# Scaling only the second pick on ScalarE, a slot sooner, and one chunk of one-hots in two slots instead of two in one

### What is the reference?

```python
xn = _layernorm(x)
x = x + _L0_attn_ref(xn, ...) + _L0_ffn_ref(xn, ...)     # linear attention; 8 gated experts, top 2
xn = _layernorm(x)
x = x + _L1_attn_ref(xn, ...) + _L1_ffn_ref(xn, ...)     # minGRU; 8 experts with GELU, top 2

# in each of the two expert layers
top_v, top_i = jax.lax.top_k(gate_scores, 2)
gate_probs = jax.nn.softmax(top_v, axis=-1)
out = gate_probs[..., 0:1] * expert_out[first pick] + gate_probs[..., 1:2] * expert_out[second pick]
```

### Which lines change?

ScalarE now scales only the second pick's results, in the slot before the one in which VectorE adds that group. VectorE multiplies the first pick with its weight and adds it to x in one fused instruction for each of a group's four tiles, as it already did in the last part, and waits for ScalarE only before it adds the second pick. In the boundary of the first layer two of the four additions move by a slot (slots 4 and 5 become 5 and 6), and the first statistics from slot 6 to 7. For the third list VectorE makes three chunks of one-hots instead of two; ScalarE makes the one that is left in two halves, in the two slots after the one in which it made two chunks.

```diff
-ACT_HOT = (3, CHUNKS, 2, CHUNKS)
+ACT_HOT = (3, CHUNKS, 3, CHUNKS)
-      1: dict(add=(4, 5, 7, 8), moments=(6, 9), ...
+      1: dict(add=(5, 6, 7, 8), moments=(7, 9), ...

 # ScalarE
-            def one_hot(s, k):
+            def one_hot(s, k, halves=(0, 1)):
                 hot, pick = one_hots(s)
                 act.wait_ge(low_ready, s + 1)
-                for i in range(k * PIECE, (k + 1) * PIECE):
+                for i in range(k * PIECE + halves[0] * PIECE // 2, k * PIECE + (halves[-1] + 1) * PIECE // 2):
                     ins = fn(hot[:, i * P:(i + 1) * P], lane[:], ACT.Abs, bias=low[:, i:i + 1], scale=-1.0)
-                ins.then_inc(hot_far, 1)
+                ins.then_inc(hot_far, len(halves))
+                if halves[-1] == 0:
+                    return
                 mine = hot[:, k * PIECE * P:(k + 1) * PIECE * P]
-                act.wait_ge(hot_far, k - ACT_HOT[s] + 1 + hots_before(s))
+                act.wait_ge(hot_far, 2 * (k - ACT_HOT[s] + 1 + hots_before(s)))
                 fn(mine, mine, ACT.Relu, bias=ones[:, 0:1], scale=-1.0).then_inc(hot_built, 1)

 # ScalarE, boundary(s, b)
-                    if b == at["add"][k]:
+                    if b == at["add"][k] - 1:
                         scale_results(a, k)
-                if b == at["build"]:
-                    for k in range(ACT_HOT[s + 1], CHUNKS):
-                        one_hot(s + 1, k)
+                for k in range(ACT_HOT[s + 1], CHUNKS):
+                    for half in range(2):
+                        if b == at["build"] + 1 + half:
+                            one_hot(s + 1, k, (half,))

 # ScalarE, scale_results(s, k)
-                for p in range(2 if s < NS - 1 else 1):
-                    to = result(s * HG + k, 1 - p)
-                    for j in range(TPS):
-                        at = (1 - p) * HT + k * TPS + j
-                        ins = fn(to[:, j * D:(j + 1) * D], ..., ACT.Identity, scale=wgt[s % 2][:, at:at + 1])
+                to = result(s * HG + k, 1)
+                for j in range(TPS):
+                    at = HT + k * TPS + j
+                    ins = fn(to[:, j * D:(j + 1) * D], ..., ACT.Identity, scale=wgt[s % 2][:, at:at + 1])
                 ins.then_inc(scaled, 1)

 # ScalarE, ffn(s)
-                    if s == NS - 1 and b in RESULTS_ADD_AT:
-                        scale_results(NS - 2, RESULTS_ADD_AT.index(b))
+                    if s == NS - 1 and b + 1 in RESULTS_ADD_AT:
+                        scale_results(NS - 2, RESULTS_ADD_AT.index(b + 1))

 # VectorE, add_results(s, k)
                 c.wait()
+                xk = group(x, g)
+                for j in range(TPS):
+                    xt, at = x[:, (g * TPS + j) * D:(g * TPS + j + 1) * D], k * TPS + j
+                    c.add(v.scalar_tensor_tensor(out=xt, in0=result(r, 0)[:, j * D:(j + 1) * D], scalar=wgt[s % 2][:, at:at + 1],
+                                                 in1=xt, op0=ALU.mult, op1=ALU.add))
+                c.wait()
                 dve.wait_ge(scaled, r + 1)
-                c.wait()
-                xk = group(x, g)
-                if s < NS - 1:
-                    c.link(v.tensor_tensor(out=xk, in0=xk, in1=group(result(r, 0), 0), op=ALU.add))
-                else:
-                    for j in range(TPS):
-                        ...                                   # the fused instructions, as above
-                    c.wait()
                 v.tensor_tensor(out=xk, in0=xk, in1=group(result(r, 1), 0), op=ALU.add).then_inc(y_added, 1)
```

More of the change, by code:

```diff
@@ L75 @@
 AT = {0: dict(scaled=-1, pace=6, ranks=2, gap=3, ranked=3, build=6, building={7: 2, 8: 2, 9: 2, 10: 2}, chunks=(8, 9, 10, 11), experts=11, listed=12),
-      1: dict(add=(4, 5, 7, 8), moments=(6, 9), scales=(10, 11, 12), mine=(13, 13, 14, 14), theirs=(13, 13, 14, 14), store=(15, 16, 16, 17),
+      1: dict(add=(5, 6, 7, 8), moments=(7, 9), scales=(10, 11, 12), mine=(13, 13, 14, 14), theirs=(13, 13, 14, 14), store=(15, 16, 16, 17),
               xT=(14, 14, 15, 15), xT_evict=(15, 15, 16, 16), proj=(15, 16, 17, 18), proj_evict=(16, 17, 18, 19),
@@ L1124, in scale_results @@
                     act.wait_ge(y_last[k], 32)
-                for p in range(2 if s < NS - 1 else 1):
-                    to = result(s * HG + k, 1 - p)
-                    for j in range(TPS):
-                        at = (1 - p) * HT + k * TPS + j
-                        ins = fn(to[:, j * D:(j + 1) * D], to[:, j * D:(j + 1) * D], ACT.Identity, scale=wgt[s % 2][:, at:at + 1])
+                to = result(s * HG + k, 1)
+                for j in range(TPS):
+                    at = HT + k * TPS + j
+                    ins = fn(to[:, j * D:(j + 1) * D], to[:, j * D:(j + 1) * D], ACT.Identity, scale=wgt[s % 2][:, at:at + 1])
                 ins.then_inc(scaled, 1)
@@ L1660, in add_results @@
                 c.wait()
-                dve.wait_ge(scaled, r + 1)
-                c.wait()
-                xk = group(x, g)
-                if s < NS - 1:
-                    c.link(v.tensor_tensor(out=xk, in0=xk, in1=group(result(r, 0), 0), op=ALU.add))
-                else:
-                    for j in range(TPS):
-                        xt, at = x[:, (g * TPS + j) * D:(g * TPS + j + 1) * D], k * TPS + j
-                        c.add(v.scalar_tensor_tensor(out=xt, in0=result(r, 0)[:, j * D:(j + 1) * D], scalar=wgt[s % 2][:, at:at + 1],
-                                                     in1=xt, op0=ALU.mult, op1=ALU.add))
-                    c.wait()
+                xk = group(x, g)
[4 more added lines that the diff above has]
+                c.wait()
+                dve.wait_ge(scaled, r + 1)
                 v.tensor_tensor(out=xk, in0=xk, in1=group(result(r, 1), 0), op=ALU.add).then_inc(y_added, 1)
```

### What did one profiled run look like?

The page is one execution under the profiler, slowest core; times in us unless marked ns, Lnnn a source line. Parts: engine busy times, 40 slices in busy tenths (PEclk is TensorE's granted clock), DMA queues, the critical chain, the costliest instruction groups (busy, mean ns, idle before and its releaser), DMA issues. The chain is left out here.

```text
span 729.3 us, 14441 instructions
## 1 busy us (share of the span) xinstructions
PE 598.0 (82%) x4076; PEld 500.6 (69%) x4076; DVE 490.4 (67%) x1151; ACT 312.0 (43%) x813; POOL 374.4 (51%) x363
## 2 busy tenths in 40 slices
PE   1978878799899999988995986759888796599990
PEld 1756766688788887778985864448876574378880
DVE  5775799789988899996465774484667245353223
ACT  3433445322222224454646555626333475544432
POOL 5415335576666666635551373335564563257760
PEclk9959999899999999999998997889899998799995
DMA  7517444343344334634962353125443271155525
GB/s 206 196 33 263 122 116 130 88 138 109 109 118 131 114 111 157 202 114 140 363 218 72 108 192 111 49 82 157 120 149 103 76 248 60 48 166 167 163 67 180
DMA packets 49850, 100.19 MB, mean 137 GB/s; under 512 B 9129, under 2 KB 18641, under 8 KB 49649
## 3 DMA queue, kind: packets, MB, share of 16 engines
q1 hardware_dynamic: 38304, 78.72, 34.6%
q0 software_dynamic: 9536, 19.55, 8.5%
q10 hardware_dynamic: 1936, 1.01, 0.5%
HBM read 83.19 MB, written 16.06 MB: 136 GB/s over the span
## 5 line engine op out<-in xcount | busy, mean ns | idle before, releaser
L582 POOL DMA_INDIRECT results<-fsc,rows x149 | 153.6, 1031 | 256.9 <-ACT fsc L1070 241.5
L574 POOL DMA_INDIRECT fsc<-sorted_tokens,tokens x149 | 150.9, 1013 | 66.6 <-issue 42.7
L834 PE MATMUL ps<-fsc,wsb 128*128 128x128 f32 x1192 | 164.2, 282 | 0.3 <-issue 0.2
L834 PEld LDWEIGHTS ps<-fsc,wsb 128*128 128x128 f32 x1192 | 148.8, 196 | 9.6 <-issue 6.7
L1763 DVE TENSOR_TENSOR fsc<-ps,b1T 128x512 f32<-128x512 f32 x78 | 53.7, 688 | 97.7 <-PE ps L834 92.9
L1080 ACT ACTIVATE fsc<-fsc 128x512 f32<-128x512 f32 x78 | 49.1, 630 | 136.4 <-DVE fsc L1763 136.4
L857 PE MATMUL ps<-big,fsc 128*128 x624 | 88.9, 287 | 21.9 <-ACT fsc L1080 16.2
L857 PEld LDWEIGHTS ps<-big,fsc 128*128 128x128 f32 x624 | 78.4, 197 | 27.7 <-issue 27.4
L841 PE MATMUL ps<-fsc,wsb 128*128 128x128 f32 x568 | 77.1, 279 | 10.9 <-DVE fsc L1758 10.9
L1062 ACT ACTIVATE fsc<-ps 128x128 f32<-128x128 f32 x149 | 40.6, 272 | 97.5 <-PE ps L813 97.3
L1758 DVE TENSOR_TENSOR fsc<-ps,fsc 128x512 f32<-128x512 f32 x71 | 49.0, 690 | 45.0 <-PE ps L841 36.1
(11 more groups left out here) (267 smaller groups left out, 859.8 us busy)
## 6 DMA issues: line engine op xcount, KB each, us to landing
wsb<-in_gu SPq DMA_DIRECT2D x71, 512.0 KB, 3.6
wsb<-in_w SPq DMA_DIRECT2D x78, 256.0 KB, 3.0
big<-results SPq DMA_DIRECT2D x24, 256.0 KB, 4.9
sorted_tokens<-xn SPq DMA_DIRECT2D x16, 256.0 KB, 2.0
fsc<-sorted_tokens,tokens POOLq DMA_INDIRECT x149, 3.1
results<-fsc,rows POOLq DMA_INDIRECT x149, 2.7
x<-in_x SPq DMA_DIRECT2D x4, 512.0 KB, 7.9
dw<-in_dw SPq DMA_DIRECT2D x1, 2048.0 KB, 8.0
```

The source lines that it names most:

```text
L574: pool.indirect_dma_start(xg[n % NXG], None, sources[s], bass.IndirectOffsetOnAxis(ap=tokens[s % 2][:, b:b + 1].bitcast(u32), axis=0))\
L582: pool.indirect_dma_start(res_d, bass.IndirectOffsetOnAxis(ap=rows[s % 2][:, b:b + 1].bitcast(u32), axis=0), yb[n % NYB], None).then_inc(y ...
L834: ins = mm(bank[at][:, cols(fc)], ws[n % NWS][:, cols(fc)], xgT[n % NXT], start=True, stop=True)
```

### What were the times without the change?

| | before |
|---|---|
| time, median of 3 runs | 733.81 us (732.47 to 735.98) |
| the profiled execution: its own time, its span | 731.0 us, 729.3 us |
| TensorE matmul busy | 598.0 us (82%) |
| TensorE weight load busy | 500.6 us (69%) |
| VectorE busy | 490.4 us (67%) |
| ScalarE busy | 312.0 us (43%) |
| GpSimd busy | 374.4 us (51%) |
| mean granted TensorE clock | 0.934 of full speed |

### What happened to the run time?

Run time went down by 5.8%.

The changed kernel takes 691.00 us (median of 4 runs, 690.73 to 691.76), against 733.68 us for the kernel before on the same chip (732.47 to 735.98): a ratio of 0.9416, with a 95% interval of 0.9392 to 0.9441. It is 42.7 us faster. 710 us was forecast, with a range of 701 to 722 us: the direction was right, the size was not.

A forecast was written before the change was run, and what follows sets the result against it. The prediction took ScalarE work in the next block's path as the bound, not TensorE or bandwidth. Gains of 5.5 + 22 + 1.3 - 2 = 27 us, with 3 held back, gave 710 us, range 701 to 722.

The forecast's parts named there:

- The one-hots: End of the first stage: ScalarE's two chunks in one slot no longer delay the next GELU; 5 to 6 us net gained.
- the kernel's end: Kernel's end: the fused operations' wait for ScalarE goes away, gaining about 1.3 us.
- What bounds these slots: Slots with an addition: VectorE waits 4.70 us for ScalarE's eight scalings; about 4.1 us a slot is freed.
- What TensorE takes back: Eight addition slots, second and third stages: TensorE's work, mainly recurrence matmuls, takes some back; 2.8 us counted each, 22 us.
- The first stretch: First expert stage: VectorE is full, so four additions lose about 2 us.
- The 3 us held back: Whole kernel: 3 us of the 27 us summed gain were not counted in the forecast.
- The way to a slower kernel: Scaling a slot sooner meets results not landed, ScalarE stalls the GELU, VectorE's added 7 us count: about 738 us; slower 0.03.

### Why was the prediction wrong: the freed time came back nearly whole?

The main cause of the 42.7 us is that VectorE no longer waits for ScalarE in the eight slots of the second and third stretch in which it adds a group of results. Those two stretches went from 35.78 and 41.63 us to 20.09 and 22.90 us, 34.4 us together. The one-hots give 5.5 us, the kernel's end 1.35 us. The forecast was 710 us, a gain of 24 us.

- **What bounds these slots: right.** The forecast was that VectorE waits for ScalarE's eight scalings, 4.70 us in the slot it looked at, ahead of the recurrence and the next bias, and that about 4.1 us a slot come free. The eight slots with an addition became shorter by 3.00, 4.18, 4.16, 3.88, 4.35, 3.72, 4.26 and 4.20 us: 31.75 us, 3.97 each.
- **What TensorE takes back: the step that failed.** The forecast kept only 2.8 of the 4.1 us a slot, 22 us, because TensorE's matmuls, the recurrence's above all, would take back 1.3 us of each slot. They took back about 0.1 us a slot. In the changed kernel VectorE waited for TensorE at the end of three of these eight slots (timeline: start, duration, instruction, idle time before and its releaser):

```profile
440.08 0.69 DVE L1761 TENSOR_TENSOR fsc<-ps,b1T 128x512 f32<-128x512 f32 x1 [1.41 <-PE ps L834]
456.32 0.69 DVE L1761 TENSOR_TENSOR fsc<-ps,b1T 128x512 f32<-128x512 f32 x1 [0.29 <-PE ps L834]
586.60 0.69 DVE L1761 TENSOR_TENSOR fsc<-ps,b1T 128x512 f32<-128x512 f32 x1 [0.66 <-PE ps L834]
```

  Only in the first did TensorE take back what was forecast: that is the slot that became 3.00 us shorter. With four more VectorE instructions in each of the eight slots (1.14 us) the two stretches grew by 8.8 us, 7.3 us of it in these slots: five grew by 1.17 us each, and only the three above hid some or all of the added work. The 1.3 us a slot came from no row. The row to look for was a busy TensorE over the whole of these stretches, and before it was busy 23.88 of 35.78 us and 27.12 of 41.63 us there, at a lowered clock. A single slot would have misled. Here are two slots that follow each other, before and then after (window and length, busy time with the count of instructions for PE, PEld, DVE, ACT and POOL, granted clock, DMA share and GB/s):

```profile
618.46:625.30 6.84, 6.70 (x40) 4.78 (x38) 2.07 (x4) 4.51 (x13) 3.20 (x4) 1.00 0.26 79
625.30:634.53 9.23, 1.15 (x8) 0.97 (x8) 4.59 (x6) 4.43 (x13) 1.94 (x2) 0.70 0.14 43
```

```profile
590.43:593.01 2.58, 2.58 (x15) 1.65 (x13) 2.42 (x8) 2.03 (x5) 1.44 (x3) 1.00 0.24 82
593.01:598.04 5.03, 4.58 (x35) 3.92 (x34) 4.93 (x10) 3.48 (x11) 3.48 (x4) 1.00 0.36 103
```

  TensorE was busy 6.70 of 6.84 us in the first, and the slot still shrank to 2.58 us: part of its matmuls moved into the next slot, where TensorE had been busy 1.15 of 9.23 us.
- **TensorE's clock: not in the forecast.** The long waits of before held the granted clock at 0.81 and 0.80 in these stretches; after the change it is 1.00. With the second pick scaled in the same slot as its addition, so that VectorE waited 18.0 us again, it was 0.82 and 0.90. Two slots of these stretches that hold no addition shrank too, by 0.47 and 2.20 us. In the latter VectorE waits for TensorE's recurrence and expert matmuls, of which the first two took 2.05 us before. Here are the first two in the kernel before and in the changed one (timeline, same columns as above):

```profile
634.73 2.05 PE L902 MATMUL ps<-scr,wz 128*128 128x512 f32 x2 [5.97 <-DVE scr L1781]
```

```profile
598.27 1.10 PE L902 MATMUL ps<-scr,wz 128*128 128x512 f32 x2 [0.67 <-DVE scr L1779]
```

  TensorE had idled 5.97 us ahead of them, and idles 0.67 us now. The Trainium skill (TensorE: Matmul & The Clock Gate, What's actually happening) says that "the default state is throttled, and activity releases the throttle"; the 0.80 and 1.00 of these stretches agree. So TensorE, from which the forecast expected a loss in every slot, added to the gain in these two.
- **The one-hots: right.** 5 to 6 us net were forecast, and the eight slots around them went from 40.62 to 35.10 us. With only this part undone the kernel took 698.34 us, about 7 us more than with it.
- **The kernel's end: right.** 1.3 us were forecast for fused instructions that no longer wait for ScalarE there; it is 1.35 us in the two traces (22.83 to 21.48 us). With the same end the traces of the four experiments took 21.2 to 22.1 us, so it is known only as 0.7 to 1.6 us.
- **The first stretch: too dear by 2 us.** VectorE was expected to be full there, so that four additions with longer work would cost 2 us. It has 1.84 us more work in these slots (25.75 us busy against 23.91), and they take as long as before (27.57 against 27.55 us): a wait of 1.9 us for ScalarE, which the sum had not counted, went away in exchange. Two of these additions also moved by a slot; no run put that back alone.
- **The 3 us held back** from the sum had no row behind them either. With the 12.4 us of the additions and the 2 us of the first stretch they are 17.4 us. The miss is 16 us by the two traces and 19 us by the medians; the rest lies in stretches that were not changed, and between the profiled runs and the medians.
- **The way to a slower kernel** did not come. The forecast feared that the scaling, a slot sooner, would meet results that had not landed. In the changed kernel ScalarE waited for such results only at the kernel's end, 7.2 us, as before. The 738 us given for this case do not follow from the median: 733.8 and 7 us are 741 us.

Why the wait went away was settled by two runs. With the second pick alone scaled on ScalarE, but in the same slot as its addition, the kernel took 710.94 us: VectorE still waited eight times, 18.0 us in all. With both picks left on ScalarE, a slot sooner, it took 693.97 us: 29.0 of the 34.4 us were there without any scaling taken from ScalarE. So the larger share is the slot sooner; moving half of the scaling to VectorE is worth the last 5.4 us in these stretches (3.0 us of the whole kernel), since ScalarE's 2.45 us for eight scalings did not always end in time (five waits, 6.5 us).

The price on VectorE was as forecast: four fused instructions of 128 columns take 1.13 to 1.14 us together (0.35 us each, one starting 0.26 us after the other) in place of one addition of 512 columns in 0.69 us. The Trainium skill (VectorE: DVE Perf Modes, The TRN2 errata) gives a fixed cost per instruction as the reason that many small ones are dearer than one large, and (N+151)/0.96 ns for an fp32 tensor_tensor of N columns; an estimate that borrows this for the fused instructions gives 1.16 us for four of 128 columns, and it gives 0.69 us for one of 512. The trace agrees with these two times, but not with the 0.29 us that it would give for one fused instruction alone.

### What carries over to other kernels?

Where engines run in a fixed order slot by slot, move the producer's work one slot sooner before you make it shorter: here the same eight scalings a slot sooner brought 29.0 us, and half of them in the old slot 14.6 us. Count freed time on the engine that sets the slots in full, unless the work of another engine, summed over the whole stretch and not over one slot, fills the time that would be left (here TensorE's 21.47 us in 22.90 us just fitted); and where a wait has idled TensorE long enough to lower its granted clock, ending it can shorten slots that held no wait (here by 2.7 us).

### What did the runs show of the hardware that was not expected?

The same pause of TensorE did not always cost the same. After 8.10 us of idle time, ahead of the same instructions, the kernel before ran one group of eight matmuls at 2.04 us and part of the next (1.45 us) before it was back at 1.06 us; with only the one-hots undone the groups took 2.05, 1.92 and 1.92 us. The five slots behind the pause took 19.76 us in one trace and 21.15 us in the other. What makes the clock come back sooner in one of them was not tried.
